# Selective scan and mixture of experts on 8 cores: y summed in channel form, the last state in two token halves, the shared expert's products and the score split moved

**Profiler page.** The page is one execution under the profiler, slowest core; times in us unless marked ns, Lnnn a source line. Parts: engine busy times, 40 slices in busy tenths (PEclk is TensorE's granted clock), DMA queues, the critical chain, the costliest instruction groups (busy, mean ns, idle before and its releaser), DMA issues.

```text
span 252.9 us, 3402 instructions; the slowest of 8 cores (249.0 to 252.9 us)
## 1 busy us (share of the span) xinstructions
PE 209.8 (83%) x1139; PEld 137.8 (54%) x1149; DVE 192.8 (76%) x348; ACT 149.3 (59%) x229; POOL 100.6 (40%) x70
## 2 busy tenths in 40 slices
PE   8588555797879559999989989487897999899994
PEld 3233122354627258457789857256685765456563
DVE  3773629959896955999978999999999766254673
ACT  2544678799839077999899993472702033253452
POOL 1130520638302129509999984978252000000000
PEclk9959959689979998999999999979999999999999
DMA  5879394055400056233363221040000000000002
GB/s 135 283 93 137 66 200 97 10 124 80 97 0 4 10 154 252 94 89 138 104 167 101 84 86 41 0 114 13 0 3 0 0 0 3 1 0 0 4 0 83
DMA packets 8257, 18.11 MB, mean 72 GB/s; under 512 B 1072, under 2 KB 3632, under 8 KB 8112
## 3 DMA queue, kind: packets, MB, share of 16 engines
q1 hardware_dynamic: 6656, 14.47, 19.1%
q0 software_dynamic: 1152, 3.15, 8.2%
q10 hardware_dynamic: 432, 0.29, 0.5%
HBM read 20.26 MB, written 0.79 MB: 83 GB/s over the span
## 4 chain that ended last, share of the span: by engine, by line
PE 47%; DVE 21%; issue 13%; POOL 9%; ACT 4%; DMA 3%; DVEq 0%; SPq 0%; POOLq 0%; ACTq 0%
PE banks L1395 8%; POOL ring L636 7%; PE banks L1315 6%; PE banks L1325 5%; DVE xin L1118 5%; PE banks L1563 4%; PE banks L1555 4%; PE banks L1421 4%; PE banks L1428 3%; DVE xn L1131 3%; PE banks L1273 3%; PE banks L1517 2%; DVE ring L1107 2%; DVE ring L1104 2%; DMA xin<-x 2%
## 5 line engine op out<-in xcount | busy, mean ns | idle before, releaser
L1395 PE MATMUL banks<-diag,uT 128*128 128x128 f32 x464 | 57.1, 280 | 7.1 <-ACT diag L830 2.9
L1395 PEld LDWEIGHTS banks<-diag,uT 128*128 128x128 f32 x464 | 55.0, 195 | 11.9 <-issue 7.3
L1107 DVE SCALAR_TENSOR_TENSOR ring<-banks,ring 128x1024 f32<-128x1024 f32 x32 | 38.0, 1219 | 6.1 <-PE banks L1395 4.7
L636 POOL TENSOR_TENSOR ring<-u,Bb 128x1024 f32<-128x1024 f32 x12 | 28.1, 2365 | 17.3 <-DMA Bb<-bc_far 17.3
L1428 PE MATMUL banks<-still 128*128 128x512 bf16 x98 | 28.7, 421 | 1.4 <-DVE still L912 1.1
L854 ACT ACTIVATE banks<-delta_own,negA 128x512 f32<-128x512 f32 x20 | 13.0, 680 | 23.2 <-DVE xin L1118 23.2
L1104 DVE SCALAR_TENSOR_TENSOR ring<-banks,ring 128x512 f32<-128x512 f32 x32 | 20.6, 684 | 7.2 <-PE banks L1395 4.6
L639 POOL TENSOR_TENSOR ring<-u_own,Bb 128x1024 f32<-128x1024 f32 x10 | 23.5, 2362 | 2.5 <-issue 1.3
L1118 DVE TENSOR_TENSOR_SCAN xin<-banks,h_first,ring 128x512 f32<-128x512 f32 x20 | 24.3, 1265 | 0.0
L603 POOL TENSOR_TENSOR u<-delta,xc 128x512 f32<-128x512 f32 x6 | 8.7, 1445 | 29.9 <-DVE delta L975 29.9
L1325 PE MATMUL banks<-xc,wf 128*128 128x512 f32 x32 | 19.1, 725 | 0.0
(11 more groups left out here) (166 smaller groups left out, 351.9 us busy)
## 6 DMA issues: line engine op xcount, KB each, us to landing
Bb<-bc_far SPq DMA_DIRECT2D x8, 512.0 KB, 4.2
Bb<-bc_own SPq DMA_DIRECT2D x4, 512.0 KB, 3.7
wuT<-w_up POOLq DMA_DIRECT2D x4, 384.0 KB, 7.4
wdT<-w_down POOLq DMA_DIRECT2D x4, 384.0 KB, 9.8
Bb<-bc_near SPq DMA_DIRECT2D x3, 512.0 KB, 6.9
xpT<-w_tail SPq DMA_DIRECT2D x1, 1032.0 KB, 6.9
xin<-x SPq DMA_DIRECT2D x2, 512.0 KB, 8.9
Cb<-bc_own SPq DMA_DIRECT2D x4, 256.0 KB, 5.6
```

What stands on the lines that cost most here:

```text
L636: g.tensor_tensor(sum_in_sbuf(q), u[:, h, a:b], row, ALU.mult).then_inc(input_pool, 1)
L1107: last = v.scalar_tensor_tensor(out=drop, in0=keep, scalar=1.0, in1=drop, op0=ALU.mult, op1=ALU.mult, accum_out=acc[:, 1, h, n:n + 1])
L1395: last = t.matmul(sum_in_psum(q)[:, col:col + P], uT[:, a // P + k, i * P:(i + 1) * P], diag[:, d % DIAGS, k * P:(k + 1) * P], start=True, ...
```

**Old kernel.**

| | us |
|---|---|
| median of 3 runs | 254.32 |
| the profiled execution, its own time | 254.67 |
| its span (core 6, the slowest) | 252.9 |
| spans of all cores | 249.0 to 252.9 |
| TensorE busy | 209.8 (83%) |
| VectorE busy | 192.8 (76%) |
| ScalarE busy | 149.3 (59%) |
| GpSimd busy | 100.6 (40%) |

**Task.**

```python
def _ssm_forward(x, ...):                       # STATE = 16
    xc = silu(conv4(x) + conv_b); delta = softplus(xc @ Wd.T + bd)
    Bm, Cm = xc @ Wb.T, xc @ Wc.T
    def step(h, inputs):                        # h: channels x 16 states
        h = exp(A * dt) * h + dt * xt_ * bt
        y = einsum('bdn,bn->bd', h, ct)         # summed over the states
    return (y * sigmoid(x @ Wg.T + bg)) @ Wo.T + bo

def moe_forward(xf, ...):                       # 8 experts, 2 chosen per token, HID = 352
    scores = sigmoid(xf @ gate_w.T)
    _, sel = top_k(scores + expert_bias, 2)
    routed_in = xf[token] * score               # then bf16 products
    h = square(relu(routed_in @ w_up.T)); routed_out = h @ w_down.T
    shared_out = square(relu(xf @ shared_w_up.T)) @ shared_w_down.T
    return routed_out summed over the 2 experts + shared_out

x = x + ssm(layernorm(x)); x = x + moe(layernorm(x))
```

**Modification.**

`sum_state` adds the products of a state with the identity as the stationary operand, as float32 matmuls over 256 columns, four calls for each state, in place of eight 128 x 128 transposes; y then stands in PSUM in channel form, half the tokens to a bank. The copies of y to SBUF and the transposes that turned it back go, and the gate reads the sums. State 15 is scanned and weighed in two token halves, after state 14 is weighed (before, state 14 was weighed after the whole scan of 15). Fill matmuls are 1 for each own state instead of 3, and none before the last sums or after the copies. The output projection is summed in other PSUM banks. The second `shared_up` comes ahead of the wait for the routing; its Relu and Square run one part at a time, and half of the first `shared_down` runs ahead of `weight(0)`. The scores are split into three bfloat16 parts by ScalarE and GpSimd while VectorE picks the experts, and one VectorE multiply by the one-hot mask replaces five small ones. `load_experts(0)` moves into a table of steps, to the same place in GpSimd's order.

```diff
-START_FILL, OWN_FILL, UNIT_FILL = 18, 8, 3
-LAST_FILL = (6, 4, 0)
-CHAIN_FILL = {"y": 2, "gated": 0, "xn2": 6, "second": 2, "route": 5}
+START_FILL, OWN_FILL, UNIT_FILL = 18, 8, 1
+LAST_FILL = (0, 0, 0)
+CHAIN_FILL = {"gated": 0, "xn2": 6, "second": 2, "route": 5}
...
-        yacc = work.rearrange("p i (k d) -> p (i k) d", d=D)
+        yacc = work.rearrange("p j (h t) -> p j h t", h=DH)
...
-        oacc = slot[0].rearrange("p i (k d) -> p (i k) d", d=D)
+        attn = slot[0].rearrange("p i (k d) -> p (i k) d", d=D)
+        oacc = attn
...
+            pool.wait_ge(route_step, 2)
+            pool.wait_ge(score_split, 1)
+            g.tensor_tensor(score_parts[:, :, 1, :], scores[:], score_parts[:, :, 0, :], ALU.subtract).then_inc(score_split, 1)
+            g.tensor_tensor(rem1[:], scores[:], score_parts[:, :, 0, :], ALU.subtract).then_inc(score_split, 1)
+            pool.wait_ge(score_split, 3)
+            g.tensor_tensor(rem2[:], rem1[:], score_parts[:, :, 1, :], ALU.subtract).then_inc(score_split, 1)
+            pool.wait_ge(score_split, 4)
+            g.tensor_copy(score_parts[:, :, 2, :], rem2[:]).then_inc(score_split, 1)
...
-            act.wait_ge(y_summed, N)
-            s.copy(ysb[:, 0:2], yacc[:, 0:2]).then_inc(y_copied, 1)
...
+            act.wait_ge(route_step, 2)
+            s.copy(score_parts[:, :, 0, :], scores[:]).then_inc(score_split, 1)
...
-            act.wait_ge(sh_up_mm, HM)
-            s.activation(shr[:, 0:HM - 1, :], shared_banks, ACT.Relu).then_inc(sh_relu, 1)
-            act.wait_ge(sh_relu, 2)
-            s.activation(shr[:, 0:HM - 1, :], shr[:, 0:HM - 1, :], ACT.Square).then_inc(sh_squared, 1)
+            for j in range(HM - 1):
+                act.wait_ge(sh_up_mm, j + 2)
+                s.activation(shr[:, j, :], shared_banks[:, j], ACT.Relu).then_inc(sh_relu, 1)
+                act.wait_ge(sh_relu, j + 2)
+                s.activation(shr[:, j, :], shr[:, j, :], ACT.Square).then_inc(sh_squared, 1)
...
             for n in range(N):
...
-                scan(n)
-                if n >= WEIGH_LAG:
-                    weigh(n - WEIGH_LAG)
-            for n in range(N - WEIGH_LAG, N):
+                if n < N - 1:
+                    scan(n)
+                    if n >= WEIGH_LAG:
+                        weigh(n - WEIGH_LAG)
+            for n in range(N - 1 - WEIGH_LAG, N - 1):
                 weigh(n)
-
-
-            dve.wait_ge(y_summed, N + 1)
-            v.tensor_copy(ysb[:, 2:4], yacc[:, 2:4]).then_inc(y_copied_v, 1)
+            for part in token_parts(N - 1):
+                scan(N - 1, part)
+                weigh(N - 1, part)
...
-                dve.wait_ge(y_turned, j + 1)
-                v.tensor_tensor(yg[:, :, two], turned[:, j], gate[:, :, two], ALU.mult).then_inc(gated, 1)
+                dve.wait_ge(y_summed, N + j)
+                v.tensor_tensor(yg[:, :, two], yacc[:, j], gate[:, :, two], ALU.mult).then_inc(gated, 1)
...
-            routed(v.tensor_tensor(sw[:], ohs[:], scores[:], ALU.mult))
-            routed(v.tensor_tensor(sw3[:, :, 0, :], ohs[:], scores[:], ALU.mult))
-            routed_all()
-            routed(v.tensor_tensor(rem1[:], sw[:], sw3[:, :, 0, :], ALU.subtract))
-            routed(v.tensor_tensor(sw3[:, :, 1, :], sw[:], sw3[:, :, 0, :], ALU.subtract))
-            routed_all()
-            routed(v.tensor_tensor(sw3[:, :, 2, :], rem1[:], sw3[:, :, 1, :], ALU.subtract))
+            dve.wait_ge(score_split, 5)
+            routed(v.tensor_tensor(sw3[:], score_parts[:], ohs[:].unsqueeze(2).broadcast_to([P, KT, 3, E]), ALU.mult))
...
-                        for k in range(part.start // P, part.stop // P):
-                            last = t.matmul(yacc[:, k, h * P:(h + 1) * P], pb[:, n % P_RING, h, k * P:(k + 1) * P], ident[:],
-                                            start=(n == 0 and h == 0 and k % 2 == 0), stop=False, is_transpose=True, skip_group_check=True)
+                        for i in range(part.start * 2 // CH, part.stop * 2 // CH):
+                            last = t.matmul(yacc[:, i, h], ident[:], pb[:, n % P_RING, h, i * CH // 2:(i + 1) * CH // 2],
+                                            start=(n == 0 and h == 0), stop=False, skip_group_check=True)
...
+            pe.wait_ge(used, FIRST_OWN + N)
...
-            fill(spare, CHAIN_FILL["y"])
-            for j, copied in enumerate((y_copied, y_copied_v)):
-                pe.wait_ge(copied, 1)
-                for h in range(DH):
-                    for k in (2 * j, 2 * j + 1):
-                        last = transpose(turned[:, j, h, k % 2 * P:(k % 2 + 1) * P], ysb[:, k, h * P:(h + 1) * P], ident[:])
-                last.then_inc(y_turned, 1)
...
             shared_up(0, HM - 1)
-            fill(spare, CHAIN_FILL["route"])
+            shared_up(1, 0)
+            fill(banks[:, 7], CHAIN_FILL["route"])
             pe.wait_ge(route_step, ROUTE_STEPS)
...
-            shared_up(1, 0)
...
-                    pe.wait_ge(sh_relu, 2)
+                    pe.wait_ge(sh_relu, 1)
...
+            pe.wait_ge(sh_squared, 1)
+            shared_down(HM - 1, True, range(2))
             weight(0)
+            shared_down(HM - 1, True, range(2, KT))
             shared_up(2, 1)
-            pe.wait_ge(sh_squared, 1)
-            shared_down(HM - 1, True)
...
-                    pe.wait_ge(sh_squared, 2)
+                    pe.wait_ge(sh_squared, e + 2)
```

More of the change, by code:

```diff
@@ L118 @@
     "pool": {
-        0: [("experts", 0, 1), ("u", 0, 0)],
+        0: [("experts", 0, 0), ("experts", 0, 1), ("u", 0, 0)],
         1: [("experts", 0, 2), ("u", 0, 1)],
@@ L255, in build @@
         halves = lambda flat, i: flat[:, i * UNIT:(i + 1) * UNIT].rearrange("p (h t) -> p h t", h=DH)
-        ysb, x1, xn2 = tiles(R_flat, 0), tiles(R_flat, 1), tiles(R_flat, 2)
+        x1, xn2 = tiles(R_flat, 1), tiles(R_flat, 2)
         yg, xn2T, fin = halves(u_flat, 0), halves(u_flat, 1), tiles(u_flat, 2)
@@ L276, in build @@
         ohs = sb("ohs", [P, KT, E])
-        sw = sb("sw", [P, KT, E])
+        score_parts = sb("score_parts", [P, KT, 3, E], BF16)
         rem1 = sb("rem1", [P, KT, E])
+        rem2 = sb("rem2", [P, KT, E])
         sw3 = sb("sw3", [P, KT, 3, E], BF16)
@@ L335, in build @@
         used = sem("used")
+        half_scanned = sem("half_scanned")
         first_made = sem("first_made")
@@ L339, in build @@
         weighted_v, weighted_p, y_summed = sem("weighted_v"), sem("weighted_p"), sem("y_summed")
-        y_copied_v, normed2_v, xn2_copied_v = sem("y_copied_v"), sem("normed2_v"), sem("xn2_copied_v")
-        y_copied, y_turned, gated, attn_mm = sem("y_copied"), sem("y_turned"), sem("gated"), sem("attn_mm")
+        normed2_v, xn2_copied_v = sem("normed2_v"), sem("xn2_copied_v")
+        gated, attn_mm = sem("gated"), sem("attn_mm")
         x1_made = sem("x1_made")
@@ L345, in build @@
         xn2_turned, xn2_copied = sem("xn2_turned"), sem("xn2_copied")
+        score_split = sem("score_split")
         score_mm, score_exp, route_step, sw_turned, sw_copied = (
@@ L651, in _ @@
             pool.wait_ge(x_loaded[-1], 16)
-            load_experts(0)
             made = 0
@@ L1109, in reduce, with scan, weigh @@
                 last.then_inc(used, 1)
-            def scan(n):
+            def scan(n, part=slice(0, CH)):
                 q = FIRST_OWN + n
-                wait_operands(q)
                 dec, inp = operands(q)
-                if n >= H_RING:
-                    dve.wait_ge(*weighted(n - H_RING))
-                for h in range(DH):
[L1118 to L1122, removed]
+                if part.start == 0:
+                    wait_operands(q)
+                    if n >= H_RING:
+                        dve.wait_ge(*weighted(n - H_RING))
+                else:
+                    dve.wait_ge(half_scanned, 1)
+                for h in range(DH):
+                    first = h_first[:, h, n:n + 1] if part.start == 0 else hb[:, n % H_RING, h, part.start - 1:part.start]
+                    last = v.tensor_tensor_scan(hb[:, n % H_RING, h, part], both(dec)[:, h, part], both(inp)[:, h, part],
+                                                first, ALU.mult, ALU.add)
+                last.then_inc(used if part.stop == CH else half_scanned, 1)
+            def weigh(n, part=slice(0, CH)):
                 if n in POOL_C:
@@ L1127, in weigh @@
                     dve.wait_ge(y_summed, n - P_RING + 1)
-                dve.wait_ge(used, FIRST_OWN + n + 1)
+                if part.stop == CH:
+                    dve.wait_ge(used, FIRST_OWN + n + 1)
+                else:
+                    dve.wait_ge(half_scanned, 1)
                 c = [k for k in range(N) if k not in POOL_C].index(n)
[L1130 to L1133, removed]
+                v.tensor_tensor(pb[:, n % P_RING, :, part], hb[:, n % H_RING, :, part],
+                                wk[:, 2 + c % 2, part].unsqueeze(1).broadcast_to([P, DH, part.stop - part.start]),
```

(18 more changed lines are left out.)

**Effect.** The kernel now needs 1.8% more time.

The changed kernel takes 259.14 us (median of 4 runs, 258.37 to 259.61) against 254.50 us for the kernel before; the ratio is 1.018, with a 95% interval of 1.0158 to 1.0202. It is slower by 4.6 us. The profiled execution took 259.26 us.

What follows compares the result with a forecast made beforehand. VectorE was taken to pace the own stage from state 4, TensorE following closely and setting the end after the scores. A projection 2.5 us later, less 0.9 us won, gave 254.3 + 2.5 - 0.9 = 255.9 us, range 253.6 to 257.4.

Steps and rivals of the forecast that it cites:

- TensorE follows VectorE too closely for dearer sums: Own stage: where TensorE also makes the input, a state costs it 4.06 us against VectorE's 3.6; projection begins 2.5 us later.
- the late inputs: Own stage: state 9's input about 0.7 us late; states 12 to 14 bring the loss to about 1.7 us at scan 14.
- the way from weighing 13 to the projection: End of own stage: 8.8 us instead of 8.0, including a 2.2 us VectorE stall before weighing 14.
- a last half sum: End of own stage, after the halves of state 15: 0.9 us, ahead of 0.5 us for the bias.
- a sum costs 1.83 us everywhere: Own stage on TensorE: four float32 calls of 256 columns make each sum cost 1.83 us instead of 0.88.
- 0.9 us are won after the scores: After the scores: 1.98 us of shared products move ahead of the wait, fills push transposes back about 1.0; 0.9 us won.
- The strongest way to the other side: Own stage: TensorE's slack absorbs dearer sums, state 14's stall is shorter; 1.7 and 0.9 us arrive, 251.8 us; faster: chance 0.17.

**Why the direction was right and the size was not.**

**That TensorE follows VectorE too closely for dearer sums: right.** The argument was that a sum of four float32 calls costs 1.83 us instead of 0.88, so that inputs come late and weighing 14 waits 2.2 us. In the changed kernel such a sum takes 1.73 us from its start to the start of what follows, and 1.89 us by its row, weighing 14 waits 2.27 us, and scans 9 and 14 wait 0.56 and 0.64 us. With fills (matmuls whose result nobody uses) added in TensorE's idle places, its clock stays at full level there, and the stage from the first scan to the projection takes 57.4 us against 54.8 on the slowest core before, 2.6 us more where 2.5 were forecast. With half of each sum left out and fills in its place it takes 54.8 us again.

The pieces in it were less exact than their total, and that the total fits so well is in part luck: the late inputs came to 1.2 us, not 1.7, and the way from weighing 13 to the projection to 9.4 us, not 8.8, since the waits between the half scans and half weighings and a last half sum of 1.13 us instead of 0.9 were left too small.

**That a sum costs 1.83 us everywhere: wrong, and about half of the miss.** This step took one price at full clock for a stage that isn't at full clock throughout. After a stretch in which TensorE has almost nothing to do (busy 0.6 of the 5 us from 160 to 165 before, 1.2 after), its granted clock is 0.50 for a while, 1.2 GHz. The sum of state 3 then takes 3.36 us, and VectorE waits 1.55 us for it on the slowest core; on three other cores the sum of state 4 is slow too, and the stage is 60.0 to 61.1 us long. The transposes of the kernel before met the same half clock, took 1.91 us, and fitted behind a scan of 2.45 us. The low clock was visible ahead of time, in the slow C row (0.49 us instead of 0.39) and transposes of that stretch. The change made it cost something: from the first scan to the projection the slowest core took 59.1 us instead of 54.8, 4.3 us more and not 2.5.

**That 0.9 us are won after the scores: right at full clock, lost in fact, and most of the rest of the miss.** Moving 1.98 us of shared products ahead of the routing wait wins 1.1 us where the clock holds: with only the part after the scores changed, 18.7 against 19.8 us from projection to first expert. In the changed kernel the two products go at half clock on all eight cores, 5.38 instead of 3.68 us, and the stage takes 20.4 us or more. As the five fills stand behind them, every microsecond the products lose pushes the transposes and all after them back; the masked scores were ready 3.0 us before.

**The main cause of the outcome:** the half clock under TensorE work that the change had lengthened or moved onto the critical path. With 22 fills added in idle places and nothing taken away, the kernel took 255.78 us instead of 259.14: 3.4 of the 4.6 us. The forecast, 255.9 us, is close to the time of the change with its clock held, which it wasn't. The rest, 1.3 us over the kernel before, is about what the stages give: the dearer sums (2.6 us) less what the part after the scores wins (1.1 us).

The Trainium skill, "TensorE: Matmul & The Clock Gate", section "What's actually happening", says that the array's clock is gated to half when it has been idle and released by activity. The own stage agrees: after a stretch with 1.2 of 5 us busy the granted clock was 0.66 over the next 5 us (0.50 while the slow sum ran), and 1.00 after the same stretch filled to 4.35 us. The shared products don't show it as plainly: with fills added and state 15 scanned whole, TensorE was busy 15.57 of 16.00 us around them on the slowest core, and they ran at half clock.

The strongest way to the other side, slack that absorbs the sums, didn't occur: in the changed kernel scan 14 waits 0.64 us for its input from TensorE, and weighing 14 2.27 us. Its terms add up to 251.7 us (254.3 - 1.7 - 0.9), not 251.8. And five fills in 1.25 us are 0.25 us each by that row, not 0.22, which is the distance from one fill to the next in a row of them; neither slip moves the forecast.

**What stays open.** Why the clock falls in the shared products. An idle TensorE in the stall ahead of weighing 14 would fit the changed kernel (8 of 8 cores), the added fills (1 of 8), the half sums with fills (none) and the whole scan of 15 (1 of 8). But the whole scan and the fills together had it on 5 of 8 cores with TensorE fully busy through the sums, and the kernel before with only the last part changed on 3 of 8. What TensorE does right before the products is alike in all of them: some fills, eight short transposes and the scores, 16 records of 8 columns in about 2.0 us. These counts are of one execution each; the same program may have it or not from core to core; what tips it between projection and scores was not isolated. Nor were the two groups of fills run apart; their split, 1.6 us or more in the own stage and 1.7 us after it, is read from the traces of the stages.

**What to carry to other kernels.**

When a change puts longer matmuls on an engine that waits a lot, price them at both clock levels: look for stretches in which the kernel before already runs slow matmuls unnoticed, and ask whether the longer ones still fit behind the other engine there. Fills that look like waste may hold the clock; thinning them together with adding real work, and leaving work out as an experiment, both change the clock, so an ablation on TensorE needs fills in place of what it takes away. And before two orders are swapped on one engine, follow what the later item waits for through the other engine's program order: here a C row for state 15, which waited for weighing 13, stood ahead of the sum that weighing 14 needed.

**What the runs showed of the hardware.**

- 1024 columns cost 0.88 us as eight float32 transposes, 1.73 us as four float32 matmuls with accumulation, and 0.43 us as two bfloat16 fills of 512 columns (0.22 us each), from start to start and all at full clock. The Trainium skill, "FP8 and Floating Point Precision", section "TensorE Precision Notes", gives true float32 four passes through the array; the ratio of 1.73 to 0.43 agrees. The transposes came at half of the matmuls' time.
- Taking TensorE work away can leave the time where it was: with half of each sum left out the mean granted clock of the cores was 0.904 to 0.924, against 0.933 to 0.958, and the kernel took 259.11 us, as it did with whole sums (259.14). With fills in their place and in the idle places it took 253.64 us.
- A granted clock of half came and went between cores of one execution that ran the same program (with only the part after the scores changed, the shared products took 3.68 us on five cores and 5.38 us on three), which is 1.7 us between cores doing the same work.
